# Softmax attention in a fused transformer kernel: one head of a pair on each half of TensorE's rows

### Which function is being tuned?

```python
q, k, v = (split_heads(x @ W.T) for W in (Wq, Wk, Wv))     # x after layer norm; 8 x 16 x 512 x 64
sim  = einsum('bhid,bhjd->bhij', q, k) * 64 ** -0.5
e    = exp(sim - max(sim, axis=-1))
attn = e / (sum(e, axis=-1) + 1e-10)
out  = einsum('bhij,bhjd->bhid', attn, v)                  # then back to 8 x 512 x 1024, @ Wo.T + bo
```

### What does the change do?

Each head of a pair keeps its q and k where the projection put them: head 0 on rows 0 to 63, head 1 on rows 64 to 127. The copies by DMA fall away. A score product is a 64-row product for each head, the two heads issued one after the other into two banks. Transposed scores are three 64-row products for each head (high by high, high by low, low by high) and a fourth, padded to 64 rows, that subtracts the maximum: a constant times a matrix that holds each maximum on the row of its query tile, made by one VectorE product from one transpose. The sums are made by four products with 32 output columns over 256 queries each, so that the inversion is 128x256; eight DMAs then spread the result over the partitions. The order of TensorE's work in a period is new: products with v are cut into pieces, and the projection of v is done for pair g rather than g+2.

```diff
-        both = [s.sb(f"both{i}", [P, 2, 2, SEQ], F16) for i in range(RING)]
-        kh = [s.sb(f"kh{i}", [P, 2, SEQ], F16) for i in range(RING)]
-        kl = [s.sb(f"kl{i}", [P, 2, SEQ], F16) for i in range(RING)]
+        high_of = [[s.sb(f"high_{n}{i}", [P, SEQ], F16) for i in range(RING)] for n in "qk"]
+        low_of = [[s.sb(f"low_{n}{i}", [P, SEQ], F16) for i in range(RING)] for n in "qk"]
...
+                def max_rows(g):
+                    dve.wait_ge(m_done, g + 1)
...
+                    nc.vector.tensor_tensor(mdiag[:], max_bank.unsqueeze(1).to_broadcast(wide), own[:].unsqueeze(2).to_broadcast(wide),
+                                            ALU.mult).then_inc(m_out, 1)
...
-                    nc.vector.reciprocal(rinv, total).then_inc(rinv_done, 1)
+                    nc.vector.reciprocal(packed, total).then_inc(packed_done, 1)
...
+                def scores(g, qt):
...
+                    for head in range(2):
+                        rows = halves[head]
+                        nc.tensor.matmul(score[head][:], high_of[0][g % RING][rows, qt * P:(qt + 1) * P], high_of[1][g % RING][rows, :],
+                                         start=True, stop=True).then_inc(s_done, 1)
...
-                    nc.tensor.matmul(turned[i % 2][:], kh[k][:, head, tile], both[k][:, 0, head, :], start=True, stop=False)
-                    nc.tensor.matmul(turned[i % 2][:], kl[k][:, head, tile], both[k][:, 1, head, :], start=False, stop=True)\
-                      .then_inc(t_done, 1)
+                    for n, (k_of, q_of) in enumerate(((high_of, high_of), (high_of, low_of), (low_of, high_of))):
+                        for head in range(2):
+                            if n == 0 and (g or kt):
+                                pe.wait_ge(exp_done, 8 * g + 2 * kt + head - 1)
+                            rows = halves[head]
+                            nc.tensor.matmul(turned[head][:], k_of[1][k][rows, tile], q_of[0][k][rows, :], start=(n == 0), stop=False)
+
+                def less_maximum(g, kt):
+                    if kt == 0:
+                        pe.wait_ge(m_out, g + 1)
+                    for head in range(2):
+                        rows = halves[head]
+                        nc.tensor.matmul(turned[head][:], unit[rows, :], mdiag[rows, :, :].rearrange("p t q -> p (t q)"), start=False,
+                                         stop=True).then_inc(t_done, 1)
...
                     for head in range(2):
-                        last = nc.tensor.matmul(sums[halves[head], :], ones[:], psum[g % 2][:, head, :], start=True, stop=True)
+                        for half in range(2):
+                            first = (2 * head + half) * QUAD
+                            last = nc.tensor.matmul(sums[first:first + QUAD, 0:HALF], ones[:],
+                                                    psum[g % 2][:, head, half * HALF:(half + 1) * HALF], start=True, stop=True)
...
                 for g in PERIODS:
-                    for i in range(UPP):
+                    for kt in range(TPB):
+                        if live(g):
+                            scores_turned(g, kt)
+                            if kt:
+                                less_maximum(g, kt)
                         if live(g + 1):
-                            scores(g + 1, i)
...
+                            scores(g + 1, kt)
+                        if kt == 0:
+                            if live(g):
+                                less_maximum(g, 0)
+                            if live(g + 2):
+                                project(g + 2, 0)
+                            if live(g - 3):
+                                output(g - 3)
+                        elif kt == 1 and live(g - 1):
+                            add_up(g - 1)
+                            values(g - 1, 0)
+                            values(g - 1, 1)
+                        elif kt == 2:
+                            if live(g + 2):
+                                project(g + 2, 1)
+                            if live(g - 1):
+                                values(g - 1, 2)
+                        elif kt == 3:
+                            if live(g - 1):
+                                values(g - 1, 3)
+                            if live(g):
+                                project(g, 2)
                             if live(g + 1):
-                                max_turned(g + 1, 0)
+                                max_turned(g + 1)
```

More of the change, by code:

```diff
@@ L552, in attn_stage @@
         M_UNIT = 64.0
-        both = [s.sb(f"both{i}", [P, 2, 2, SEQ], F16) for i in range(RING)]
-        kh = [s.sb(f"kh{i}", [P, 2, SEQ], F16) for i in range(RING)]
-        kl = [s.sb(f"kl{i}", [P, 2, SEQ], F16) for i in range(RING)]
-        part = [s.sb(f"part_{n}", [P, 2, SEQ], F16) for n in "qk"]
-        vv = [s.sb(f"v{i}", [P, TPB, P]) for i in range(4)]
+        HALF = SEQ // 2
+        QUAD = P // 4
+        high_of = [[s.sb(f"high_{n}{i}", [P, SEQ], F16) for i in range(RING)] for n in "qk"]
+        low_of = [[s.sb(f"low_{n}{i}", [P, SEQ], F16) for i in range(RING)] for n in "qk"]
+        vv = [s.sb(f"v{i}", [P, TPB, P]) for i in range(2)]
         pT = [s.sb(f"pT{i}", [P, 2, TPB, SEQ]) for i in range(2)]
         psum = [mem["w_attn"][:, i, :].rearrange("p (h q) -> p h q", h=2) for i in range(2)]
-        total, rinv = mem["w_attn"][:, 2, 0:SEQ], mem["w_attn"][:, 2, SEQ:2 * SEQ]
-        nmax = [s.sb(f"nmax{i}", [P, P]) for i in range(2)]
-        mrow = [s.sb(f"mrow{i}", [TPB, P], F16) for i in range(2)]
+        total, packed, rinv = mem["w_attn"][:, 2, 0:HALF], mem["w_attn"][:, 2, HALF:SEQ], mem["w_attn"][:, 2, SEQ:2 * SEQ]
+        nmax = s.sb("nmax", [P, P])
+        own = s.sb("own", [P, TPB])
+        mdiag = s.sb("mdiag", [P, TPB, P], F16)
+        unit = s.sb("unit", [P, P], F16)
         oT = [s.sb(f"oT{i}", [P, SEQ]) for i in range(2)]
-        ones = mem["spare"][:, 0:DH]
+        ones = mem["spare"][:, 0:QUAD]
         score = [s.bank(f"score{i}") for i in range(2)]
@@ L567, in attn_stage @@
         pv, sums, proj, out = (s.bank(n) for n in ("pv", "sums", "proj", "out"))
[L568 to L575, removed]
+        max_bank = sums[:, HALF:HALF + P]
+        (set_up, qk_done, v_done, hi_done, lo_done, v_out, s_done, s_read, m_done, m_out, t_done, exp_done, chain, added,
+         sums_done, total_done, packed_done, rinv_in, pv_done, o_done, out_done, biased, x_added) = (s.sem(n) for n in (
+             "set_up", "qk_done", "v_done", "hi_done", "lo_done", "v_out", "s_done", "s_read", "m_done", "m_out", "t_done",
+             "exp_done", "chain", "added", "sums_done", "total_done", "packed_done", "rinv_in", "pv_done", "o_done", "out_done",
+             "biased", "x_added"))
+        R_DMAS = 8
         halves = (slice(0, DH), slice(DH, P))
         live = lambda g: 0 <= g < PAIRS_ALL
[L578 to L591, removed]
+        PERIODS = range(-2, PAIRS_ALL + 3)
         with nc.Block() as block:
@@ L597, in _ @@
                 clear_spent(sp, mem)
-                def to_rows(g, which, part_i):
-                    src = part[which]
-                    k = g % RING
+                for g in range(PAIRS_ALL):
+                    sp.wait_ge(packed_done, g + 1)
+                    if g:
+                        sp.wait_ge(o_done, g)
                     for head in range(2):
[L603 to L637, removed]
+                        for half in range(2):
+                            first = (2 * head + half) * QUAD
+                            for to in (head * DH, head * DH + QUAD):
+                                sp.dma_start(rinv[to:to + QUAD, half * HALF:(half + 1) * HALF], packed[first:first + QUAD, :])\
+                                  .then_inc(rinv_in, 16)
@@ L639, in _ @@
             @block.gpsimd
             def _(pool):
-                links = 0
                 for g in range(PAIRS_ALL):
[L643 to L656, removed]
+                    if g >= 2:
+                        pool.wait_ge(sums_done, g - 1)
@@ new lines, in _ @@
+                    for kt in range(1, TPB):
+                        for head in range(2):
+                            acc = psum[g % 2][:, head, :]
+                            before = pT[g % 2][:, head, 0, :] if kt == 1 else acc
+                            pool.wait_ge(exp_done, 8 * g + 2 * kt + head + 1)
+                            if kt > 1:
+                                pool.wait_ge(chain, 4 * g + 2 * (kt - 2) + head + 1)
+                            done = nc.gpsimd.tensor_tensor(acc, before, pT[g % 2][:, head, kt, :], ALU.add)
+                            done.then_inc(chain if kt < TPB - 1 else added, 1)
@@ L663, in _, with neg_max @@
             def _(dve):
[L664 to L675, removed]
+                def neg_max(g, qt):
+                    if qt == 0 and g:
+                        dve.wait_ge(m_done, g)
+                    for head in range(2):
```

(156 more changed lines are left out.)

54 lines of the change are left out of this document (11 added, 43 removed).

### What did one profiled run look like?

One profiled execution on the slowest core, in us unless ns is written; L12 is line 12 of the kernel. 1 busy time (PEld: TensorE's weight loads), 2 busy tenths in 40 slices (PEclk: granted clock), 3 DMA queues, 4 the chain that ended last, 5 costly groups with the idle time before them and its releaser, 6 DMA issues. The chain is left out here.

```text
span 2146.5 us, 29789 instructions
## 1 busy us (share of the span) xinstructions
PE 1585.0 (74%) x9139; PEld 927.4 (43%) x9139; DVE 1576.7 (73%) x3212; ACT 926.0 (43%) x2102; POOL 1026.1 (48%) x1332
## 2 busy tenths in 40 slices
PE   0546389999999999999995456409847888862496
PEld 0334234444444444444442334406626767652273
DVE  5888668888888888888886887717757777774384
ACT  0111345555555555555552222206616767641372
POOL 0112245555555555555552222475725555627474
PEclk9889589999999999999997779559969999975698
DMA  6000022222222222222210000023320000002245
GB/s 192 0 0 1 15 60 60 60 60 59 60 60 60 60 57 61 58 60 59 58 50 1 1 0 0 33 71 96 88 82 1 1 2 1 1 4 72 70 110 153
DMA packets 126010, 104.05 MB, mean 48 GB/s; under 512 B 19680, under 2 KB 120480, under 8 KB 125856
## 3 DMA queue, kind: packets, MB, share of 16 engines
q1 hardware_dynamic: 111616, 77.75, 14.1%
q0 software_dynamic: 8704, 18.89, 2.6%
q10 hardware_dynamic: 5536, 5.52, 0.9%
HBM read 29.32 MB, written 22.30 MB: 24 GB/s over the span
## 5 line engine op out<-in xcount | busy, mean ns | idle before, releaser
L770 ACT ACTIVATE at_pT<-at_turned 128x512 f32<-128x512 f32 x512 | 305.5, 597 | 289.3 <-PE at_turned L837 270.2
L669 DVE TENSOR_REDUCE at_nmax<-at_score 128x1 f32<-128x512 f32 x512 | 337.1, 680 | 69.5 <-PE at_score L814 66.3
L648 POOL TENSOR_TENSOR m_rows<-at_pT 128x512 f32<-128x512 f32 x128 | 162.3, 1268 | 376.1 <-ACT at_pT L770 376.1
L691 DVE RECIPROCAL m_rows<-m_rows 128x512 f32<-128x512 f32 x64 | 214.6, 3353 | 37.8 <-ACT m_rows L776 37.8
L875 PE MATMUL at_pv<-at_pT,at_v 128*64 128x512 f32 x1024 | 230.6, 592 | 0.0
L814 PE MATMUL at_score<-at_kh,at_both 128*128 128x512 f16 x512 | 197.8, 387 | 20.9 <-DVE at_nmax L669 16.7
L836 PE MATMUL at_turned<-at_both,at_kh 128*128 128x512 f16 x512 | 194.9, 381 | 0.4 <-ACT at_pT L770 0.3
L837 PE MATMUL at_turned<-at_both,at_kl 128*128 128x512 f16 x512 | 194.8, 380 | 0.0
L1056 POOL DMA_INDIRECT by_token<-m_ysb,m_dest x144 | 137.9, 957 | 88.6 <-DVE m_ysb L1136 54.5
L656 POOL TENSOR_TENSOR m_rows<-m_rows,at_pT 128x512 f32<-128x512 f32 x128 | 162.7, 1271 | 10.3 <-ACT at_pT L770 0.3
L652 POOL TENSOR_TENSOR m_rows<-m_rows,at_pT 128x512 f32<-128x512 f32 x128 | 162.5, 1270 | 10.4 <-ACT at_pT L770 0.5
(11 more groups left out here) (309 smaller groups left out, 3702.0 us busy)
## 6 DMA issues: line engine op xcount, KB each, us to landing
at_both<-at_part_q SPq DMA_DIRECT2D x128, 128.0 KB, 2.4
at_kh<-at_part_k SPq DMA_DIRECT2D x256, 64.0 KB, 2.0
m_xin<-by_expert SPq DMA_DIRECT2D x144, 72.0 KB
at_both<-at_part_q SPq DMA_DIRECT2D x128, 64.0 KB, 2.0
at_kl<-at_part_k SPq DMA_DIRECT2D x128, 64.0 KB, 2.0
m_rows<-by_token SPq DMA_DIRECT2D x32, 256.0 KB, 4.8
by_token<-m_ysb,m_dest POOLq DMA_INDIRECT x144, 2.3
m_x<-in_x SPq DMA_DIRECT2D x8, 256.0 KB, 4.5
```

The lines of the kernel that those rows point to most:

```text
L648: nc.gpsimd.tensor_tensor(acc, pT[g % 2][:, head, 0, :], pT[g % 2][:, head, 1, :], ALU.add).then_inc(chain, 1)
L669: nc.vector.tensor_reduce(nmax[head][:, qt:qt + 1], score[use % 2][:], AX.X, ALU.max, negate=True)\
L691: nc.vector.reciprocal(rinv, total).then_inc(rinv_done, 1)
L770: nc.scalar.activation(pT[g % 2][:, head, kt, :], turned[i % 2][:], ACT.Exp).then_inc(exp_done, 1)
```

### What were the times without the change?

| | before |
|---|---|
| time, median of 3 runs | 2151.6 us (2149.99 to 2154.16) |
| the profiled execution's own time | 2148.2 us |
| its span in the profile | 2146.5 us |
| PE busy (matmul) | 1585.0 us, 74% |
| DVE busy | 1576.7 us, 73% |
| ACT busy | 926.0 us, 43% |
| POOL busy | 1026.1 us, 48% |

### What happened to the run time?

Change in run time: -3.5%.

The changed kernel takes 2076.75 us (median of 8 runs, 2073.89 to 2078.37) where the kernel before takes 2150.97 us (8 runs); the ratio is 0.9652, with a 95% interval of 0.9641 to 0.9662. That is 74.2 us less.

What follows compares the result with a forecast made beforehand. TensorE was taken to bound the attention stage. About 1.5 us removed a period, against 0.9 for shape changes and perhaps 0.2 of wait, was put at net 0.4 to 0.8; 0.6 x 64 = 38 us gave 2113 us, range 2060 to 2170.

Steps and rivals of the forecast that it cites:

- TensorE bounds the stage, VectorE does not: Attention stage: TensorE busy 97.31 of 100 us, VectorE 81.37; VectorE, with half its 3353 ns inversion gone, stays off the path.
- Two heads on separate rows run side by side: Score products: two heads on separate rows expected to overlap like those on separate columns, eight products becoming four slots, 0.87 us less.
- The removed work, about 1.5 us a period: TensorE's period: scores 0.87 us less, sums 0.45 less, one of two transposes gone, 0.2 less; about 1.5 us.
- Nine more changes of shape: TensorE changes between whole, half-row and split-column products eleven times a period instead of twice; estimated cost 0.9 us.
- A wait of 0.2 us on the maxima's chain: Transpose, VectorE product and subtraction have one run of scores as cover; a wait of perhaps 0.2 us a period.
- Net 0.6 us a period, 38 us in all: Attention stage: net 0.4 to 0.8 us less a period, taken as 0.6 x 64 = 38 us.
- Nothing counted at the edges: The forecast counted its 38 us as 64 periods' savings, all in the attention stage, with no term for the stage's edges.
- The other side, no side-by-side running at all: The two heads' 64-row products do not overlap: 40 slots for 24, about 2335 us; slower by over 0.2% given 0.28.
- The milder form: Milder form of the slower case: changes of shape at 0.25 us each, ending at about 2170 us; no chance of its own.

### Why was the prediction right?

The kernel got 74.2 us faster, 2150.97 to 2076.75 us. **The main cause: the 64-row products of the two heads (scores, transposed scores, and those that subtract the maxima) lie on different halves of TensorE's rows and run side by side, two in one slot of 0.22 us, the distance from one start to the next.** With all of them put on the same rows, and nothing else changed, the kernel took 2364.5 us; with the score products alone on the same rows it took 2129.5 us. Those 53 us are the part of the gain that was new: the kernel before already got two of three partial products from one 128-row product, so its transposed scores took 16 slots as they do now, and only the scores fell from eight slots to four.

Point by point:

- *TensorE bounds the stage, VectorE does not.* Right. Halving VectorE's inversion in the kernel before took 10 of its 81 busy us in 100 and left the time at 0.999 of before (0.9973 to 1.0006). Whether the changed kernel needs the halved inversion is not shown: VectorE is busy in 76 of 100 us with it.
- *Two heads on separate rows run side by side, as two heads on separate output columns already did.* Right: a pair starts 0.22 us after the pair before it, and 0.43 us when the two heads share rows. The premise holds too: in the kernel before, the products with v start in twos, 7 ns apart, every 0.43 us. The Trainium skill's page "TensorEngine Tiling (Array Packing)", section Key Properties, says that "tiles operate independently"; this trace agrees, with the two heads' starts 3 ns apart. The inference from column halves to row halves was the step that decided the sign.
- *The removed work, about 1.5 us a period.* In the trace, where one period falls from 13.46 to 12.48 us, the scores save 0.87 us. The transposes of the maxima save 0.51 us and not 0.2: TensorE had waited 0.25 us a period for a maximum just ahead of a score product, and that wait went. The forecast left it out although the row stood in the timeline of the kernel before. The sums save 0.34 us with their change of shape included, of a forecast 0.45. Together 1.72 us for 1.52. The output product, which the forecast left as it was, takes 0.12 us less as well; the runs do not show why.
- *Nine more changes of shape (between whole, 64-row and split-column products), 0.9 us.* Right in size: seven more, made by narrowing the product that subtracts the maxima to 4 rows, took the kernel to 2119.8 us, 0.10 us each. In the changed period the changes appear as +0.35 us in the products with v, +0.11 in the projections and about +0.4 where the four runs of 64-row products end, 0.86 together. The 0.86 us for four products with v, from which the forecast worked out the 0.1, does not stand in the rows that it names, but the changed kernel bears it out: eight products in a run take 0.86 us more than four (1.87 and 1.01). The Trainium skill's page "TensorEngine Tiling (Array Packing)", section Key Properties, says that changing the tiling mode drains the engine. The trace shows a cost of 0.10 us at a change, and not what the engine does in it.
- *A wait of 0.2 us on the maxima's chain.* Wrong: TensorE is busy 100.00 of 100 us. The chain (transpose, VectorE product, subtraction) takes 1.08 us, just what the transpose, three pairs of transposed products and one pair of scores fill on TensorE. With that pair of scores moved away, the chain took 1.07 us and a wait of 0.19 us a period appeared. The cover was enough, and only just.
- *Net 0.6 us a period, 38 us in all.* Too small, in the direction foreseen: measured are 1.04 us as a mean over 63 periods, 65.5 us. The forecast's own terms give less still, 1.52 - 0.9 - 0.2 = 0.42 us, so the 0.6 already left the chain's wait out. The same terms in the one period of the trace are 1.72 - 0.86 - 0, and with 0.12 for the output they give its 0.98 us. The terms that were mis-sized most are the two waits: 0.25 us that went and was put at nothing, and 0.2 us that was counted and did not come.
- *Nothing counted at the edges.* The rest, 9.4 us, lies there: the first transposed product comes 13.1 us earlier, since less set-up (TensorE's first idle time falls from 10.25 to 3.65 us), no copies by DMA (hidden within the periods, but not ahead of the first) and no projection of v stand ahead of it, and the end is 3.7 us longer, as its last normalisation waits 6.3 us for the DMAs that spread the inverse, with no work left to cover them. This split is read from the two traces; no run isolates it.
- *The other side, no side-by-side running at all: about 2335 us.* It did not come. With all 64-row products on the same rows the kernel took 2364.5 us, 30 us above that sum, which counts none of the changes of shape.
- *The milder form, changes of shape at 0.25 us each: about 2170 us.* This sum does not come out: nine such changes are 2.25 us against 1.5 removed, 0.75 us a period more or about 2200 us, so the range ended below what this rival would have given. At the measured 0.10 us a change it did not matter.

The sign was reasoned; the size was half of what came, 38 us of 74, and the 9.4 us at the edges were not looked for.

What the design of the change gives is seen by other runs. Padding the product that subtracts the maxima from 4 rows to 64 adds no time of its own (with a change of shape behind it, each takes 0.32 us) and saves 43 us of changes of shape. Putting all score products into the runs of 64-row products saves 35 us: with two of the four pairs elsewhere the kernel took 2111.4 us, and about a third of the 35 us is the wait for the maxima that then stands open.

### What carries over to other kernels?

Where two independent products fill only half the rows, put them on different halves: the pair costs one. Here they also went into different banks; one bank for both was not tried. If another trick already fills all the rows, as the stacked high and low parts did here, count slots, for only the products that used half of them gain. Then keep products of one shape together, and pad a small product to the shape of its neighbours: here each change cost 0.10 us, about half of a 512-column product. Read every idle entry in the period before as a term of the sum.

### What did the runs show of the hardware that was not expected?

- Two 64-row products ran side by side even when three products of head 0 were issued before the first of head 1: 2073.4 us against 2076.75, with the two heads' first products 10 ns apart. The order of issue was expected to cost 111 us and cost nothing. Where head 1's first product had to wait for its exponential (six of the 256 key tiles, which are 128 keys of a pair each), head 0's three went ahead without it, at 271.38, 271.60 and 271.82 us, and head 1's first came at 271.87. The rows' halves behave as if each had a queue of its own, at least three products deep. How much deeper was not tried, and the trace does not show for certain at which point between the kernel's text and the array the order is dissolved. The Trainium skill's page "TensorE: Matmul & The Clock Gate", section "The mechanism", says that products start and end in the program's order, without reordering; if the program's order is that of the kernel's text, this trace disagrees, with head 1's first product at 10 ns and head 0's second at 226 ns after head 0's first.
- A product over 4 rows of 128 was no shorter than one over 64: its start stood 0.32 us ahead of the next product's, of another shape, and 64-row products of the same run also stand 0.32 us ahead of a product of another shape.
